# Expert weights turned by VectorE from 32x32 blocks instead of by TensorE and ScalarE; two waits of a slot moved forward

### What is the reference?

```python
x = x + attention(layernorm(x), ctx, ctx, Wq, Wk, Wv, Wo)   # x 4x256x512, ctx 4x1601x512; 32 heads of 16, 8 kv heads
hid = layernorm(x)
w = top2(softmax(hid @ gate_w.T))                            # 16 experts
gate, up = hid @ g.T, hid @ u.T                              # g, u: 896 x 512 (16 experts x 56)
h = silu(gate) * up
x = x + einsum("bei,hei,be->bh", h, d, w)                    # d: 512 x 896
```

### What was edited?

The 32x32 transposition of VectorE turns each square of a tile in place of that square. So g, u and d are now loaded with their 32x32 blocks already exchanged: one part of g or u (128 columns) is four transfers of 32 partitions x 28 blocks x 32 elements, one part of d (128 columns) four transfers of 32 partitions x 16 blocks x 32 elements. Each run of 32 elements is 128 bytes. There are 8 parts of g and u and 7 of d. One VectorE instruction per part writes the turned weights. The ring of buffers is 4 of 128x896 instead of 8 of 128x512; the places at which parts are turned are new, and the gate's transposition is at the last place of job 7. In the attention two waits that stood ahead of a group's first product of probabilities and values (for the values and for the copied sums of the group before) now stand at the start of that slot and behind its scores.

```diff
-    RING = 8
-    ring = [k.at(f"raw{i}", [P, D], (AT_WO if i < 4 else AT_EARLY_END) + 2 * KB * (i % 4)) for i in range(RING)]
+    RING = 4
+    ring = [k.at(f"blocks{i}", [P, F], (AT_WO if i < 2 else AT_EARLY_END) + 4 * F * (i % 2)) for i in range(RING)]
...
-    W_PLACES = [(1, 6)] + [(n, hook) for n in (2, 3, 4, 6, 7) for hook in (2, 6)]
+    GATE_PLACE = (7, 7)
+    PARTS_ = 2 * C + FC
+    BLOCK_PLACES = [(1, 6), (2, 7), (3, 4), (3, 6)] + [(4, hook) for hook in (2, 4, 6)] + [
+        (QUERIES[0], m) for m in range(C)] + [(6, 1)] + [(7, hook) for hook in (2, 4, 6)]
...
+    def block_part(n):
+
+        if n < 2 * C:
+            return ring[n % RING][:], (k.gT_full, k.uT_full)[n // C][:, n % C, :]
+        return ring[n % RING][:, 0:D], k.dT_full[:, n - 2 * C, :]
...
+        def load_blocks(n):
+
+            if n == 2:
                 sp.wait_ge(w_ready, len(W_COLS))
             if n >= RING:
-                sp.wait_ge(w_turned, n - RING + 1)
...
-            sp.dma_start(dst, src).then_inc(raw_loaded[n % RING], 16)
+                sp.wait_ge(blocks_turned, n - RING + 1)
+            for a in range(P // SQUARE):
+                here = slice(SQUARE * a, SQUARE * (a + 1))
+                if n < 2 * C:
+                    col = P * (n % C) + SQUARE * a
+                    src = (k.g, k.u)[n // C][:, col:col + SQUARE]
+                else:
+                    row = P * (n - 2 * C) + SQUARE * a
+                    src = k.d[:, row:row + SQUARE]
+                src = src.rearrange("(b j) i -> j b i", j=SQUARE)
+                dst = block_part(n)[0][here, :].rearrange("j (b i) -> j b i", i=SQUARE)
+                sp.dma_start(dst, src).then_inc(blocks_loaded[n % RING], 16)
...
-        def turn_weights(at):
...
-            for c, block in enumerate(raw_blocks(at)):
-                mm = pe.transpose(w_bank[at % 2][:, size * c:size * (c + 1)], block, k.ident[0:size, 0:size])
-            mm.then_inc(w_turned, 1)
...
-        def copy_weights(at):
-            act.wait_ge(w_turned, at + 1)
...
-            nc.scalar.activation(turned_home(at), src.rearrange("p (c n) -> p c n", c=C), ACT.Copy).then_inc(w_copied, 1)
...
+        def turn_blocks(n, place):
+            at = BLOCK_HOOKS.get((n, place))
+            if at is not None:
+                dve.wait_ge(blocks_loaded[at % RING], 64 * (at // RING + 1))
+                if at == 2 * C:
+                    dve.wait_ge(consts, CONSTS)
+                src, dst = block_part(at)
+                nc.vector.transpose(dst, src).then_inc(blocks_turned, 1)
...
         def p_v(h, i, t):
             g, s = FOUR * h + i, TILES * i + t
             pe.wait_ge(probs_ready, 2 * (TILES * g + t + 1))
-            if t == 0:
-                pe.wait_ge(v_ready, 2 * (g + 1))
-                pe.wait_ge(pv_free, g + 1)
...
         def slot(h, i, t, last):
+            if t == BEHIND:
+                values_there(h, i)
             rows_of_slot(h, i, t, 0, last)
             scores(h, i, t)
+            if t == BEHIND:
+                sums_copied(h, i)
             rows_of_slot(h, i, t, 1, last)
             p_v(h, *divmod(TILES * i + t - BEHIND, TILES))
```

More of the change, by code:

```diff
@@ L145, in project @@
     turn_banks = [k.bank[:, i, :] for i in range(4)]
-    w_bank = [k.bank[:, 2 + i, :] for i in range(2)]
+    gate_bank = k.bank[:, 2, 0:C * E]
     kq_bank = [k.bank[:, 4 + i, :] for i in range(2)]
@@ L175, in project @@
     consts = sem("consts")
-    raw_loaded = [sem(f"raw_loaded{i}") for i in range(RING)]
+    blocks_loaded = [sem(f"blocks_loaded{i}") for i in range(RING)]
+    blocks_turned = sem("blocks_turned")
     gate_loaded = sem("gate_loaded")
-    w_turned, w_copied = sem("w_turned"), sem("w_copied")
+    gate_turned, gate_copied = sem("gate_turned"), sem("gate_copied")
     gate_zero, gate_lo = sem("gate_zero"), sem("gate_lo")
@@ L220, in project @@
     TILE_HOOK = {0: (0, 1), 3: (2, 3)}
-    W_TILES = 3 * FC + 1
-    W_PLACES = [(1, 6)] + [(n, hook) for n in (2, 3, 4, 6, 7) for hook in (2, 6)]
-    W_HOOKS = {place: (2 * at, 2 * at + 1) for at, place in enumerate(W_PLACES)}
+    GATE_PLACE = (7, 7)
+    PARTS_ = 2 * C + FC
+    BLOCK_PLACES = [(1, 6), (2, 7), (3, 4), (3, 6)] + [(4, hook) for hook in (2, 4, 6)] + [
+        (QUERIES[0], m) for m in range(C)] + [(6, 1)] + [(7, hook) for hook in (2, 4, 6)]
+    BLOCK_HOOKS = {place: n for n, place in enumerate(BLOCK_PLACES)}
+    assert len(BLOCK_HOOKS) == PARTS_
     ROW_PLACES = [(QUERIES[1], m) for m in range(C)] + [(n, hook) for n in range(QUERIES[1] + 1, N_JOBS)
@@ L227, in project @@
     ROW_HOOKS = {place: step for step, place in enumerate(ROW_PLACES)}
-    assert len(ROW_HOOKS) == EARLY and 2 * len(W_HOOKS) == W_TILES
-    NORM_PLACES = (((2, 2), (2, 4), (2, 6), (3, 1), (3, 3), (3, 5)), ((6, 0), (6, 2), (6, 4), (6, 5), (6, 6), (6, 7)))
+    assert len(ROW_HOOKS) == EARLY
+    NORM_PLACES = (((2, 0), (2, 2), (2, 4), (2, 6), (3, 1), (3, 2)), ((6, 0), (6, 2), (6, 4), (6, 5), (6, 6), (6, 7)))
     NORM_HOOKS = {place: (u, part) for u in range(2) for part, place in enumerate(NORM_PLACES[u])}
[L232 to L248, removed]
+    def block_part(n):
+        if n < 2 * C:
+            return ring[n % RING][:], (k.gT_full, k.uT_full)[n // C][:, n % C, :]
+        return ring[n % RING][:, 0:D], k.dT_full[:, n - 2 * C, :]
     x_rows = k.x.rearrange("b s d -> (b s) d")
@@ L284, in load_weights @@
             sp.dma_start(wraw[:, :, lo:hi], src).then_inc(w_loaded[i], 16)
-        def load_raw(n):
-            if n == 4:
+        def load_blocks(n):
+            if n == 2:
                 sp.wait_ge(w_ready, len(W_COLS))
             if n >= RING:
-                sp.wait_ge(w_turned, n - RING + 1)
[L292 to L297, removed]
-            sp.dma_start(dst, src).then_inc(raw_loaded[n % RING], 16)
+                sp.wait_ge(blocks_turned, n - RING + 1)
[10 more added lines that the diff above has]
+                sp.dma_start(dst, src).then_inc(blocks_loaded[n % RING], 16)
         def store(n):
@@ L309, in store @@
                                      .rearrange("p (b q) -> p b q", b=2)).then_inc(stored[i % 2], 16)
+                    at = BLOCK_HOOKS.get((n, m), PARTS_) + RING
+                    if at < PARTS_:
+                        load_blocks(at)
                 return
@@ L326, in sync @@
         load(nc.sync, 1)
-        load_raw(0)
-        load_raw(1)
         load_weights(2, k.wq)
@@ L331, in sync @@
         load_x(nc.sync, 0)
-        for n in range(2, RING):
-            load_raw(n)
+        for n in range(RING):
+            load_blocks(n)
         for n in range(N_JOBS):
@@ L337, in sync @@
                 k.put_max(sp, 0, 0)
+            here = [BLOCK_HOOKS[place] + RING for place in BLOCK_PLACES if place[0] == n and n not in QUERIES]
+            for at in here[:-1]:
+                if at < PARTS_:
+                    load_blocks(at)
             store(n)
-            if 1 <= n <= 4:
-                for at in range(RING + 4 * (n - 1), min(RING + 4 * n, 3 * FC)):
-                    load_raw(at)
+            for at in here[-1:]:
+                if at < PARTS_:
+                    load_blocks(at)
             if n == QUERIES[0]:
@@ L383, in gpsimd @@
         pool.wait_ge(gate_zero, 1)
-        pool.wait_ge(w_turned, W_TILES)
+        pool.wait_ge(blocks_turned, PARTS_)
         k.fix_rows(pool, 2)
@@ L403, in turn, with turn_gate @@
             mm.then_inc(turned, 1)
-        def turn_weights(at):
[L406 to L412, removed]
-            for c, block in enumerate(raw_blocks(at)):
-                mm = pe.transpose(w_bank[at % 2][:, size * c:size * (c + 1)], block, k.ident[0:size, 0:size])
-            mm.then_inc(w_turned, 1)
+        def turn_gate():
+            pe.wait_ge(gate_loaded, 16)
+            for c in range(C):
+                mm = pe.transpose(gate_bank[:, E * c:E * (c + 1)], gate_raw[:, P * c:P * (c + 1)], k.ident[0:E, 0:E])
+            mm.then_inc(gate_turned, 1)
         def rows_beside(n, hook):
@@ L420, in rows_beside @@
             if step == 0:
-                pe.wait_ge(w_copied, W_TILES)
+                pe.wait_ge(gate_copied, 1)
                 pe.wait_ge(gate_lo, 1)
@@ L430, in beside @@
                 turn(n + 1, j)
-            for at in W_HOOKS.get((n, hook), ()):
-                turn_weights(at)
+            if (n, hook) == GATE_PLACE:
+                turn_gate()
             if (n, hook) == SCORE_PLACE:
@@ L529, in std_of, with copy_gate @@
                                  bias=k.eps[:]).then_inc(std_ready, 1)
-        def copy_weights(at):
-            act.wait_ge(w_turned, at + 1)
[L533 to L537, removed]
-            nc.scalar.activation(turned_home(at), src.rearrange("p (c n) -> p c n", c=C), ACT.Copy).then_inc(w_copied, 1)
+        def copy_gate():
+            act.wait_ge(gate_turned, 1)
+            act.wait_ge(gate_zero, 1)
```

(30 more changed lines are left out.)

### Where does the old version spend its time?

One profiled execution on the slowest core, in us unless ns is written; L12 is line 12 of the kernel. 1 busy time (PEld: TensorE's weight loads), 2 busy tenths in 40 slices (PEclk: granted clock), 3 DMA queues, 4 the chain that ended last, 5 costly groups with the idle time before them and its releaser, 6 DMA issues.

```text
span 824.8 us, 19913 instructions
## 1 busy us (share of the span) xinstructions
PE 815.3 (99%) x6682; PEld 467.3 (57%) x6682; DVE 650.7 (79%) x861; ACT 554.4 (67%) x1031; POOL 110.7 (13%) x271
## 2 busy tenths in 40 slices
PE   8999999999999999999999999999999999999998
PEld 7988777544444444444444444444444458888886
DVE  3545577699999999999999999999999988533434
ACT  4655334488888889888888888888888963311111
POOL 3800100212000200200200200200120402000000
PEclk9999999999999999999999999999999999999999
DMA  9998564242322332233223222322330030000101
GB/s 321 342 273 229 178 194 141 77 117 62 81 62 61 66 88 60 47 89 78 48 61 87 66 61 63 90 58 51 84 68 25 27 125 14 1 0 1 52 0 52
DMA packets 56277, 74.23 MB, mean 90 GB/s; under 512 B 14109, under 2 KB 38173, under 8 KB 56241
## 3 DMA queue, kind: packets, MB, share of 16 engines
q1 hardware_dynamic: 49824, 61.16, 28.2%
q10 hardware_dynamic: 6417, 12.59, 4.7%
HBM read 56.02 MB, written 17.70 MB: 89 GB/s over the span
## 4 chain that ended last, share of the span: by engine, by line
PE 94%; DVE 2%; DMA 2%; ACT 1%; issue 0%; POOL 0%; SPq 0%; ACTq 0%; POOLq 0%
PE psum L1073 28%; PE psum L103 25%; PE psum L1034 18%; PE psum L1054 16%; PE psum L401 3%; DMA tok<-in_ctx_dram 1%; PE psum L414 1%; PE psum L1107 1%; DMA k_parts<-outlo 1%; ACT probs L1159 1%; PE psum L497 1%; PE psum L503 0%; PE psum L1572 0%; PE psum L1323 0%; DVE res L1645 0%
## 5 line engine op out<-in xcount | busy, mean ns | idle before, releaser
L1190 DVE TENSOR_REDUCE piece_max<-psum 128x2 f32<-128x804 f32 x512 | 488.0, 993 | 36.4 <-PE psum L1034 32.7
L1126 ACT ACTIVATE probs<-psum 128x512 f32<-128x512 f32 x790 | 425.8, 597 | 56.9 <-PE psum L1054 37.2
L1073 PE MATMUL psum<-probs,vg 128*32 128x256 f32 (+1 forms) x3328 | 264.4, 391 | 0.6 <-ACT probs L1159 0.5
L1034 PE MATMUL psum<-ks,qs 48*128 48x402 f32 x1024 | 214.1, 400 | 0.7 <-DVE piece_max L1190 0.4
L1054 PE MATMUL psum<-qs,ks 50*128 50x512 f32 x790 | 182.0, 430 | 0.0
L1034 PEld LDWEIGHTS psum<-ks,qs 48*128 48x128 f32 x1024 | 96.9, 183 | 109.6 <-issue 71.2
L1073 PEld LDWEIGHTS psum<-probs,vg 128*32 128x32 f32 (+1 forms) x3328 | 65.6, 108 | 117.0 <-ACT probs L1126 96.4
L1054 PEld LDWEIGHTS psum<-qs,ks 50*128 50x128 f32 x790 | 90.2, 180 | 66.7 <-ACT probs L1126 64.1
L843 POOL COPY vg<-v 128x192 f32 (+1 forms) x64 | 15.2, 268 | 319.0 <-PE psum L1073 318.8
L615 DVE TENSOR_TENSOR tokTlo<-psum,tokThi 128x512 fp32r<-128x512 f32 (+1 forms) x60 | 37.6, 667 | 22.6 <-ACT tokThi L520 22.5
L520 ACT ACTIVATE tokThi<-psum 128x512 fp32r<-128x512 f32 (+1 forms) x60 | 32.0, 586 | 30.5 <-PE psum L401 30.3
(11 more groups left out here) (157 smaller groups left out, 744.6 us busy)
## 6 DMA issues: line engine op xcount, KB each, us to landing
ks<-k_parts SPq DMA_DIRECT2D x64, 200.1 KB, 3.7
tok<-in_ctx_dram ACTq DMA_DIRECT2D x10, 1024.0 KB, 6.1
ks<-k_parts SPq DMA_DIRECT2D x64, 100.1 KB, 3.5
qs<-q_parts SPq DMA_DIRECT2D x64, 64.0 KB, 3.1
raw_pv<-pv SPq DMA_DIRECT2D x32, 128.0 KB, 2.5
k_parts<-outhi SPq DMA_DIRECT2D x12, 256.0 KB, 2.1
k_parts<-outlo SPq DMA_DIRECT2D x12, 256.0 KB, 2.6
q_parts<-outhi SPq DMA_DIRECT2D x8, 256.0 KB, 3.6
```

The costliest lines, as they stand in the source:

```text
L1034: mm = pe.matmul(bank[:, half, 0:PIECE], qs[i % FOUR][rows, P * j:P * (j + 1)], ks[i % FOUR][rows, STARTS[piece]:STARTS[piece] + PIECE], s ...
L1073: mm = pe.matmul(pv_bank[32 * j:32 * (j + 1), :], vg[i % 2][0:keys(t), t, :], probs[s % FOUR][0:keys(t), S * j:S * (j + 1)], start=t == 0, ...
L1126: nc.scalar.activation(probs[s % FOUR][0:keys(t), HALF * half:HALF * (half + 1)], score_bank[n % HALVES % 3][0:keys(t), :], ACT.Exp, scale ...
L1190: nc.vector.tensor_reduce(both[:, :, step:step + 1], bank[:, :, 0:PIECE], AX.X, ALU.max).then_inc(rows_free, 1)
```

### How long did it take before?

| | before |
|---|---|
| time, median of 3 runs | 826.41 us (826.38 to 826.8) |
| the profiled execution's own time | 826.56 us |
| span of its profile | 824.8 us |
| PE busy | 815.3 us (99%) |
| DVE busy | 650.7 us (79%) |
| ACT busy | 554.4 us (67%) |
| chain that ended last, PE's share | 94% |
| of it the weight transposes (line 414) | 1% |
| product of probabilities and values (line 1073), PE idle before it | 0.6 us of 3328 matmuls |
| granted TensorE clock | full in all 40 slices |

### Did it help?

Slower: a run takes 2.4% more time than it did.

The changed kernel takes 846.79 us (median of 4 runs: 842.07, 843.0, 850.57, 851.82) against 826.52 us. The ratio is 1.0239, with a 95% interval of 1.0205 to 1.0274: it is slower. The profiled execution took 850.57 us, with a span of 848.6 us.

The account below looks back on a forecast made before the run. The prediction took TensorE to set the projection's pace: 826.4 - 11.0 (transposes removed) + 2 (TensorE held up by turns) + 1 (late tokens and blocks) = 818.4 us, range 813 to 836 us.

Parts of the forecast that it names:

- Tokens and blocks may be late by a microsecond or so in all: Before 80 us: with transfers already at 0.93 to 1.01, 43,008 weight packets delay tokens and blocks; 1 us added.
- 18 us from 12.7 ns a packet: Weight transfers before 80 us: 43,008 packets take 34 us of 16 engines, where 5.5 MB had taken 16 us.
- Most of these 11.0 us should come off the end: Projection: 84 transposes leave TensorE, nothing waits for the weights until the attention's end; 11.0 us taken off.
- The other side: Before 80 us: 18 us of added transfers not absorbed, VectorE waits for blocks, TensorE behind it; about 833 us, slower 0.34.
- The turns on VectorE: Projection: 15 pieces, 1.1 us for 896 elements and 0.65 us for 512, about 13 us of VectorE time.
- The 2 us allowed for TensorE behind them: Projection: VectorE works in order, so a turn ahead of a low part can hold TensorE up; 2 us added.
- The moved waits at nothing: Attention: TensorE hardly waits ahead of the product of probabilities and values, so moving the two waits costs nothing.

### Why was the prediction wrong?

The forecast was 818.4 us and faster; measured were 846.79 us. The main cause is the number of transfer packets: the expert weights now arrive in 43,008 runs of 128 bytes, in a stretch in which the transfer engines were already full. With those short runs alone put into the kernel before, TensorE's transposes and all else kept, the time went from 826.23 to 844.28 us. With long runs put into the changed kernel it fell to 830.44 us.

- **"Tokens and blocks may be late by a microsecond or so in all" failed by a factor of ten, and it is the largest miss.** The added transfer time itself was forecast well: 18 us from 12.7 ns a packet, and 18.1 us in the trace (80.4 to 98.5 us of all 16 engines). But the forecast charged only 1 us of it to the kernel, although the transfers were at 0.93 to 1.01 until 80 us. With no free time there it went for the most part into the kernel: job 8, in which the first row maximum is taken, came to it 13.8 us later, or 17.5 us with the short runs alone. That the 17.5 us come so near to 18 us may be chance in part: TensorE stood still for only 9.9 us of them and was busy for 7.6 us longer, at a mean granted clock of 0.92 instead of 1.00. How much of the 7.6 us a full clock would have saved isn't shown.
- **"Most of these 11.0 us should come off the end" failed too.** It took a TensorE busy for 20 of 20 us as the only limit. The same stretches showed the transfers at 0.93 to 1.01, and until the first row maxima they needed 80.4 us of 90 us. Two engines were near their limit together, and here relief of the one was worth nothing while the other stayed: with long runs and the TensorE work gone, the part up to job 8 took 90.4 us, against 87.6 us before. With most of the weights' bytes taken away as well it took 81.0 us, and the kernel 823.44 us. Even then only 6.6 of the 11.0 us came. The term itself was too large: TensorE's busy time in that part fell by 8.4 us (84.1 to 75.7 us). And TensorE stood still for 1.8 us more, mostly between 30 and 40 us and between 60 and 70 us, where VectorE was busy for 9.96 and 9.60 of 10 us.
- **Either miss alone turns the sign.** Without the 11.0 us the forecast's sum gives 829.4 us; with the 11.0 us and 18 us of delay in place of 1 us it gives 835.4 us.
- **The other side was named, but priced too low.** The slower case, full transfer engines before 80 us, is what happened. Its 833 us (826.4 - 11.0 + 18) took off 11.0 us of TensorE work that weren't to be had; without that it would have been 844 us, and the kernel with the short runs alone took 844.28 us. The link was also a different one at first: not VectorE before missing blocks (4.6 us), but SyncE, held up to 5.51 us in one issue, with the stores of keys behind it and ScalarE waiting 27.7 us for its buffers. When ScalarE issued the stores instead, VectorE waited 15.2 us for blocks and the time was still 840.2 us. Which wait shows the lack changed with the order of issue; the lack of transfer time stayed.
- **The turns on VectorE were sized right**: 13.6 us in 15 pieces, 1.10 and 0.70 us each. The 2 us allowed for TensorE behind them fit the 1.8 us of the kernel with few bytes; but that kernel, like the changed one, also normalises the tokens of the first queries two or three places earlier than the kernel before, so the share of the turns isn't shown.
- **The moved waits at nothing: nearly.** Put alone into the kernel before they gave 827.63 against 826.72 us, within the interval; the loop of the attention took 1.3 us longer in the changed kernel and 1.7 us longer with the waits alone.
- **Not foreseen: the clock.** From 175 to 195 us of the profiled execution TensorE ran at 0.50 of its clock, the lower of its two levels (1.2 GHz), which made the start of the attention 8.7 us longer: from the last key part to the first copy of a group's sums it took 26.7 us, and 17.9 to 18.0 us in the seven other traces. Two of the four executions of the changed kernel, at about 851 us, have a mean clock of 0.977 and 0.982; the two at 842 and 843 us have 0.992. So without this stretch the loss is about 16 us, and the median lies between the two kinds. Besides this, the clock was down in and after the gaps of jobs 0 to 7 (0.80 from 40 to 60 us); that part is in the 13.8 us and wasn't separated. What brings the fall at 175 us on stays open: with the moved waits taken out of the changed kernel all four executions were at 840.74 to 844.42 us, but single executions of the kernel before and of that with the moved waits alone also reach 835 and 836 us at a mean clock of 0.987.

The Trainium skill, page "DMA: Bandwidth & Descriptors", section "Why small descriptors are slow (HBM only)", says that each packet carries a fixed overhead inside the transfer engine and each operation 32 bytes of descriptor traffic, whatever its size. The traces agree in kind: 223 GB/s instead of 342 GB/s from 20 to 40 us at the same full engines. They don't show which of the two it is.

### What carries over to other kernels?

Before work is moved from a busy engine to transfers, look at both in the same stretch: here, where TensorE and the transfers were both full, taking work from the one gained nothing and adding 18 us to the other cost 14 to 18 us. Price a new layout in DRAM by its packets: 128-byte runs at 12.7 ns, as measured in the kernel before (132 packets in 3.5% of 16 engines for 3 us), come to 10 GB/s for one engine of 16, where the 342 GB/s of its long runs are 21 GB/s each. And a share of free transfer time counted over the whole program (the profile shows 0.3 in the attention) is no room for transfers that are issued in the first 85 us.

### What did the runs show of the hardware?

- SyncE was held in issues of many packets, and what stood behind them in its queue waited too. Shortest, median and longest of 16 issues in ns, of 896 packets each in the changed kernel (first line) and of 32 rows of 3584 bytes each with long runs (second line):

```profile
L294 SPq DMA_DIRECT2D blocks<-in_L_ffn_g_dram x16: 544/850/5512, 8.4 to 37.0; - x16
```

```profile
L291 SPq DMA_DIRECT2D blocks<-in_L_ffn_g_dram x16: 311/422/588, 8.6 to 22.1; - x16
```

- Full transfer engines alone didn't hold it: with long runs their share was 1.00 to 1.08 from 5 to 25 us, in the changed kernel 0.98 from 0 to 20 us and 1.00 from 20 to 40 us.
- TensorE's clock fell in a gap of the changed kernel and stayed low after it. TensorE did nothing from 35 to 40 us; the granted clock was 0.79 in that stretch, 0.50 from 40 to 45 us and 0.69 from 45 to 50 us, when it was busy again. In these lines stand the stretch in us, its length, the busy time of TensorE's matmuls, its weight loads, VectorE, ScalarE and GpSimd, then the granted clock, the share of the transfer engines and GB/s:

```profile
35.00:40.00 5.00, 0.00 (x0) 0.00 (x0) 0.00 (x0) 0.00 (x0) 0.00 (x0) 0.79 1.13 215
40.00:45.00 5.00, 0.79 (x4) 0.79 (x5) 3.13 (x5) 2.06 (x4) 0.00 (x0) 0.50 1.02 243
45.00:50.00 5.00, 5.00 (x32) 4.96 (x31) 4.36 (x7) 2.85 (x7) 0.00 (x0) 0.69 0.98 248
...
170.00:175.00 5.00, 4.62 (x31) 2.24 (x34) 2.89 (x5) 4.60 (x10) 4.25 (x8) 0.94 0.28 105
175.00:180.00 5.00, 5.00 (x34) 1.63 (x28) 2.92 (x4) 2.73 (x6) 0.67 (x4) 0.50 0.59 146
```

- Less expected was the fall at 175 us: TensorE had been busy for 4.62 of the 5 us before it, and stayed at 0.50 until 195 us while it was busy without a gap. In the trace of the kernel before the same transition, with 4.69 of 5 us, had no such fall:

```profile
155.00:160.00 5.00, 4.69 (x28) 2.47 (x26) 3.02 (x5) 3.72 (x8) 3.32 (x8) 1.00 0.28 105
160.00:165.00 5.00, 5.00 (x54) 2.05 (x51) 4.58 (x6) 4.22 (x9) 1.58 (x5) 1.00 0.43 100
```
